# Cross-attention and FFN on one core: scores by plain float32 matmuls on 64-row array tiles, transposes one group later, Wo by halves

## The chip, the cores and the metric

The kernel runs on one core of one Trainium2 chip. Times are device microseconds (us) of one execution. A trace is one execution recorded by the profiler; its span begins with the first instruction and ends with the last, and its own time lies a little above the span.

## The reference, cut to what matters

Four sequences of 1024 rows and 256 features attend to four contexts of 77 rows; keys and values have one head of 16 features that all 16 query heads share. Everything is float32.

```
x = x + (softmax(q(ln(x)) . k(ctx) / sqrt(16)) . v(ctx)) @ Wo + bo      # per head, 16 heads of 16
x = x + relu(ln(x) @ W1 + b1) @ W2 + b2                                 # 256 -> 1024 -> 256
q = ln(x) @ Wq + bq,  k = ctx @ Wk + bk,  v = ctx @ Wv + bv
```

## The kernel before

**Tiling.** The 4096 rows go through in eight blocks of 512 rows, each four tiles of 128 rows. Block i does its attention while the FFN of block i-1 is made; blocks 2 to 6 are one loop, 0, 1 and 7 are written out. After block 7 the FFN of that block follows by itself. Every engine has its own instruction list, written by hand, with semaphores between them; there is no planner.

**Precision.** A product that must be good to float32 is made of three float32r matmuls: high by high, low by high, high by low (`mm3`, L265; `PASSES`). High parts are ScalarE evictions, low parts VectorE or GpSimd subtractions. Value products, key and value projections and transposes are plain float32 matmuls or transposes.

**Scores.** A unit is one tile of 128 rows by eight heads, eight units per block. For the scores of a unit (L289) the eight heads are two groups of four, 64 query features each. `qT` holds for each group the high part of the queries in partitions 0 to 63 and the low part in 64 to 127, all 128 partitions being the contraction; `k_cur` holds the keys of four heads (4 x 77 = 308 columns) against it, once high and once low. So a unit's scores are four float32r matmuls of 128 rows by 308 columns: two groups, each with `k_cur` high and low. The high parts are four ScalarE evictions of 64 partitions (L486), the low parts four VectorE operations (L616, `query_low`), and GpSimd makes `k_cur` with two products (L764).

**A unit on TensorE** (`transpose_unit`, L326): with an FFN behind it six matmuls of the hidden layer (`ffn_in`), then five transposes of the differences of unit k into `t_ps`, then the scores of unit k+2. VectorE takes the maxima and subtracts them, ScalarE takes the exponential, evicts the hidden layer twice, GpSimd makes its low part.

**The rest of a block** (`step`, L342). Four groups of value matmuls (L358) on two 64-column halves of the array, each group into one bank of `s_ps` (3, 2, 1, 0). Behind group `ROWS_AFTER` (1, the second) stand the transposes of the next block's normed rows into `t_ps` (L279). ScalarE takes logarithm and exponential of the denominators (L519, L522), VectorE multiplies (L672); ScalarE splits off the high part of each half of the attention (L544), VectorE the low part (L622). Then on TensorE: two tiles of the FFN's second matmul (`ffn_out`), the output projection with Wo as a whole (four tiles, two halves of the contraction, three passes each, L380), the queries of the next block, a third tile of `ffn_out`, the transposes of the second normed rows, the first scores of the next block (`scores_0`), the fourth tile, `scores_1`. In block 0 there is no FFN: queries come first, then Wo, then matmuls without use that keep TensorE's clock up (`keep_warm`). In block 7 there are no next rows: `ffn_out(0)`, Wo, `ffn_out(1)`, `ffn_out(2)`, transposes, `ffn_out(3)`.

GpSimd adds the bias `bo` to the next x (L757) behind the second normed rows of a block; only then may the next x be loaded over the old one, and VectorE's statistics of it (L583) stand between the units of the next block.

Of the kernel before, what the change touches and what calls it, by code (L numbers as in the profile page):

```python
# [65 lines left out]
def xattn_ffn(nc, x, ctx, Wq, bq, Wk, bk, Wv, bv, Wo, bo, W1, b1, W2, b2, out):  # L66
# [14 lines left out]
    with stack:  # L81
# [6 lines left out]
        bq_sb = sb("bq_sb", [GD, GROUPS])  # L88
# [8 lines left out]
        k_rep = sb("k_rep", [P, 2, NB * KEYS])  # L97
        p_mask = sb("p_mask", [P, HH])
        k_mask = sb("k_mask", [P, GH])
        k_cur = sb("k_cur", [P, 2, GH, KEYS], F32R)  # L100
# [8 lines left out]
        qT = sb("qT", [P, GROUPS, BLK], F32R)  # L109
# [67 lines left out]
        q_ps, q_hi, q_lo = sem("q_ps"), sem("q_hi"), sem("q_lo")  # L177
# [21 lines left out]
        ROWS_AFTER = 1  # L199
# [7 lines left out]
        def pair_rows(g, pair):  # L207

            row, den = (g % 2) * VM + pair * 2 * DH, pair * VM + 2 * DH
            return slice(row, row + 2 * DH), slice(den, den + 2 * DH)  # L210

# [10 lines left out]
        def _(eng):  # L222
# [7 lines left out]
            eng.dma_start(bq_sb[:, :], bq.rearrange("(g p) -> p g", p=GD), allow_slow_non_contiguous=True).then_inc(bias_loaded, 16)  # L230
# [33 lines left out]
        def _(eng):  # L264
# [49 lines left out]
            def ffn_out(t, out=None, waits=None):  # L314
# [6 lines left out]
                if out is None:  # L321
                    out = g_ps[:, t // 2, (t % 2) * D:(t % 2 + 1) * D]
                mm3(out, hidden_rows,
                    lambda b, k: w2[:, b, k, :], range(FC)).then_inc(y_ps, 1)

# [16 lines left out]
            def step(i, ffn, more, ffn_before=True):  # L342
# [34 lines left out]
                eng.wait_ge(att_lo, 2 * (i + 1))  # L377
                for tp in range(2):
                    for t in (2 * tp, 2 * tp + 1):
                        last = mm3(t_ps[:, tp, (t % 2) * D:(t % 2 + 1) * D],  # L380
                                   lambda a, c: attT[:, a, c, t * P:(t + 1) * P],
                                   lambda b, c: wo[:, b, c, :], range(KC))
                    last.then_inc(o_ps, 1)
# [17 lines left out]
            def scores_0(i):  # L401

                eng.wait_ge(q_lo, GROUPS * i + 2)
# [3 lines left out]
            def scores_1(i):  # L407
                eng.wait_ge(q_lo, GROUPS * (i + 1))
# [57 lines left out]
        def _(eng):  # L466
# [32 lines left out]
            def step(i, ffn, more):  # L499
# [14 lines left out]
                for g in range(VB):  # L514
                    eng.wait_ge(pv_ps, 4 * i + g + 1)
                    hf = g // 2
                    for pair in range(2):
                        num, den = pair_rows(g, pair)
                        nc.scalar.activation(rden[num, hf, :], s_ps[den, values_bank(g), :], ACT.Ln).then_inc(log_done, 1)  # L519
                    bank = bank_rows(g)  # L520
                    eng.wait_ge(log_done, 8 * i + 2 * (g + 1))
                    nc.scalar.activation(rden[bank, hf, :], rden[bank, hf, :], ACT.Exp, scale=-1.0).then_inc(inv_done, 1)  # L522
                    if g == 2:
                        att_high(i, 0)
                    if more and g == ROWS_AFTER:
                        rows_high(xnT, xnT_ps, xnT_hi, i + 1)
                att_high(i, 1)
                if more:
                    query_high(i + 1, 0)
                if more and not ffn:  # L530
                    query_high(i + 1, 1)
                inv_std(1, i)
                if more and ffn:
                    query_high(i + 1, 1)
# [21 lines left out]
            nc.scalar.activation(k_rep[:, HI, :].bitcast(F32R), s_ps[:, 0, 0:NB * KEYS], ACT.Identity,  # L556
# [4 lines left out]
            query_high(0, 0)  # L561
            query_high(0, 1)
# [17 lines left out]
        def _(eng):  # L580
# [30 lines left out]

            def query_low(i, groups):
                for g in groups:
                    m, j = divmod(g, 2)
                    eng.wait_ge(q_hi, GROUPS * i + g + 1)
                    nc.vector.scalar_tensor_tensor(qT[GD:P, g, :], s_ps[j * GD:(j + 1) * GD, query_bank(m), :],  # L616
                                                   bq_sb[:, g:g + 1], f(qT[0:GD, g, :]),
                                                   ALU.add, ALU.subtract).then_inc(q_lo, 1)
# [28 lines left out]
            def step(i, ffn, more):  # L647
# [20 lines left out]
                for g in range(VB):  # L668
# [6 lines left out]
                    if g == 2:  # L675
                        att_low(i, 0)
                    if more and g == ROWS_AFTER:
                        rows_low(xnT, xnT_hi, xnT_lo, i + 1)
                att_low(i, 1)
                if not ffn:  # L680
                    query_low(i + 1, (0, 1, 2))
# [4 lines left out]
                for tp in range(2):  # L686
                    eng.wait_ge(o_ps, 2 * i + tp + 1)
                    nc.vector.tensor_tensor(x2[:, 2 * tp:2 * tp + 2, :],
                                            t_ps[:, tp, :].rearrange("p (t d) -> p t d", d=D),
# [6 lines left out]
                if more:  # L696
                    query_low(i + 1, (0, 1) if ffn else (3,))
# [3 lines left out]
                if more and ffn:  # L701
                    query_low(i + 1, (2, 3))
# [24 lines left out]
            eng.wait_ge(setup_act, 2)  # L727
            nc.vector.scalar_tensor_tensor(k_rep[:, LO, :].bitcast(F32R), s_ps[:, 0, 0:NB * KEYS], bk_sb[:, :],
# [174 lines left out]
```

## Time and profile before

| | us |
|---|---|
| median of 3 runs | 414.32 (412.47 to 415.64) |
| the profiled execution: its own time | 413.71 |
| the profiled execution: its span | 412.0 |
| mean granted TensorE clock, share of full | 0.992 |
| TensorE matmuls busy | 392.9 |
| VectorE busy | 291.2 |
| ScalarE busy | 233.3 |
| GpSimd busy | 160.7 |

Engines in the rows: PE is TensorE's matmul side, PEld its weight load, DVE VectorE, ACT ScalarE, POOL GpSimd. Matmuls are pipelined: the duration of one contains its way out of the array, so what a matmul costs in a stream is the distance of two starts. L358 is line 358 of the kernel. Where a plain float32 matmul is in the program, the trace has two matmul instructions.

### The profile page before, as it was taken

What the parts mean: (1) busy time and instruction counts of PE and PEld (TensorE: products, weight loads), DVE (VectorE), ACT (ScalarE), POOL (GpSimd) and SP (SyncE); (2) the same over time, 40 slices, a digit from 0 to 9 for tenths busy, and PEclk for the clock granted to TensorE, in tenths of its full rate; (3) what the DMA queues carried; (4) which work ended last, traced back from release to release, by engine and by line L of the source; (5) the groups of instructions that cost most, each with busy time, mean ns of one, the idle gap of its engine ahead of it and who ended that gap; (6) DMA issues with size and microseconds to landing.
All of it is one profiled execution on the core that took longest, in us unless ns stands there. A gap on an engine that the chain in (4) does not pass through costs nothing.

```text
span 412.0 us, 7044 instructions
## 1 busy us (share of the span) xinstructions
PE 392.9 (95%) x2514; PEld 318.7 (77%) x2514; DVE 291.2 (71%) x567; ACT 233.3 (57%) x400; POOL 160.7 (39%) x170
## 2 busy tenths in 40 slices
PE   7978799999999999999999999999999999997997
PEld 7864588669984898759984898749985798847887
DVE  4597797488965797497965798487965797455441
ACT  2748716883469446783378445793368544781370
POOL 3663027720385026720386025830295124820120
PEclk9999899999999999999999999999999999998999
DMA  4900001000200001000200002000200000000101
GB/s 122 291 5 2 2 6 47 1 2 25 79 0 2 27 32 46 0 0 25 76 0 0 25 5 72 0 0 25 76 0 0 0 25 27 1 0 2 51 2 51
DMA packets 13303, 11.85 MB, mean 29 GB/s; under 512 B 2739, under 2 KB 13031, under 8 KB 13287
## 3 DMA queue, kind: packets, MB, share of 16 engines
q1 hardware_dynamic: 12743, 11.60, 8.9%
q8 instruction: 10, 0.16, 0.2%
q10 hardware_dynamic: 544, 0.03, 0.1%
q14 instruction: 6, 0.05, 0.0%
HBM read 7.44 MB, written 4.19 MB: 28 GB/s over the span
## 4 chain that ended last, share of the span: by engine, by line
PE 80%; DVE 9%; ACT 6%; DMA 2%; issue 2%; POOL 1%; SPq 0%; ACTq 0%; DVEq 0%; POOLq 0%
PE g_ps L271 39%; PE t_ps L336 7%; PE s_ps L293 7%; PE s_ps L271 7%; PE t_ps L271 7%; PE s_ps L358 7%; PE t_ps L279 4%; DVE s_sub L643 2%; ACT rden L519 2%; DVE y L593 1%; DVE smax L639 1%; DMA ctx_sb<-in_ctx_dram 1%; ACT hT L492 1%; ACT h_f L496 1%; DVE xn L603 1%
## 5 line engine op out<-in xcount | busy, mean ns | idle before, releaser
L271 PE MATMUL g_ps<-x2nT,w 128*128 128x512 f32 x384 | 98.8, 394 | 0.8 <-DVE x2nT L609 0.8
L785 POOL TENSOR_TENSOR hT<-h_f,hT 128x512 fp32r<-128x512 f32 x56 | 72.0, 1287 | 56.2 <-ACT h_f L496 55.1
L271 PEld LDWEIGHTS g_ps<-w,hT 128*128 128x128 f32 x672 | 78.7, 188 | 6.2 <-issue 5.7
L505 ACT ACTIVATE pT<-t_ps 128x640 f32<-128x640 f32 x60 | 42.4, 707 | 69.3 <-PE t_ps L336 68.8
L271 PE MATMUL g_ps<-w,hT 128*128 128x256 f32 x672 | 80.9, 278 | 0.0
L271 PEld LDWEIGHTS g_ps<-x2nT,w 128*128 128x128 f32 x384 | 68.6, 188 | 13.6 <-ACT h_f L496 1.5
L639 DVE TENSOR_REDUCE smax<-s_ps 128x8 f32<-128x616 f32 x64 | 50.9, 795 | 22.2 <-PE s_ps L293 21.5
L358 PE MATMUL s_ps<-pT,v_cur 128*64 128x512 f32 x256 | 58.2, 598 | 0.0
L757 POOL TENSOR_TENSOR xb<-x_sb,bo_bc 128x1024 f32<-128x1024 f32 x8 | 19.1, 2388 | 95.4 <-DVE xn L603 95.4
L643 DVE TENSOR_TENSOR s_sub<-s_ps,smax 128x616 f32<-128x616 f32 x64 | 51.2, 800 | 5.6
L672 DVE TENSOR_TENSOR att<-s_ps,rden 32x512 f32<-32x512 f32 x64 | 43.8, 684 | 12.2 <-ACT rden L522 11.0
L293 PE MATMUL s_ps<-k_cur,qT 128*128 128x308 f32 x256 | 51.1, 321 | 0.8 <-DVE qT L616 0.7
L336 PE MATMUL t_ps<-ident,s_sub 128*128 128x128 f32 x300 | 42.7, 273 | 1.6 <-DVE s_sub L643 1.6
L496 ACT ACTIVATE h_f<-g_ps,b_sb 128x512 f32<-128x512 f32 x64 | 44.0, 688 | 0.0
L336 PEld LDWEIGHTS t_ps<-ident,s_sub 128*128 128x128 f32 x300 | 36.1, 140 | 9.9 <-DVE s_sub L643 2.8
L486 ACT ACTIVATE qT<-s_ps,bq_sb 64x512 fp32r<-64x512 f32 x32 | 22.0, 686 | 34.2 <-PE s_ps L271 33.6
L358 PEld LDWEIGHTS s_ps<-pT,v_cur 128*64 128x64 f32 x256 | 17.0, 136 | 30.5 <-issue 30.5
L519 ACT ACTIVATE rden<-s_ps 32x512 f32<-32x512 f32 x64 | 37.8, 590 | 3.4 <-PE s_ps L358 1.9
L293 PEld LDWEIGHTS s_ps<-k_cur,qT 128*128 128x128 f32 x256 | 37.4, 189 | 1.1 <-DVE qT L616 1.0
L492 ACT ACTIVATE hT<-g_ps,b_sb 128x512 fp32r<-128x512 f32 x50 | 34.2, 684 | 4.8 <-PE g_ps L271 4.4
L789 POOL TENSOR_TENSOR x2b<-x,b_bc 128x256 f32<-128x256 f32 x32 | 24.8, 778 | 26.4 <-DMA out_dram<-x2b 26.4
L271 PE MATMUL t_ps<-wo,attT 128*128 128x256 f32 x192 | 28.0, 307 | 5.0 <-DVE attT L622 5.0
(80 smaller groups left out, 428.6 us busy)
## 6 DMA issues: line engine op xcount, KB each, us to landing
x_sb<-in_x_dram SPq DMA_DIRECT2D x7, 512.0 KB, 3.5
out_dram<-x2b SPq DMA_DIRECT2D x14, 256.0 KB, 2.1
w_raw<-in_L_ffn_W_dram SPq DMA_DIRECT2D x2, 1024.0 KB, 8.4
x_sb<-in_x_dram SPq DMA_DIRECT2D x2, 256.0 KB, 3.1
out_dram<-x2b SPq DMA_DIRECT2D x4, 128.0 KB, 1.7
ctx_sb<-in_ctx_dram SPq DMA_DIRECT2D x1, 308.0 KB
wq_raw<-in_L_xattn_Wq_dram SPq DMA_DIRECT2D x1, 256.0 KB, 4.7
wo_raw<-in_L_xattn_Wo_dram SPq DMA_DIRECT2D x1, 256.0 KB, 5.0
```

Source lines behind the costliest of these rows:

```text
L271: last = nc.tensor.matmul(o, lhs(a, s), rhs(b, s), start=(j == 0), stop=(j == n - 1))
L293: last = nc.tensor.matmul(s_ps[:, 2 * (u % 2) + j, 0:GROW], qT[:, 2 * hf + j, t * P:(t + 1) * P], k_cur[:, a, :, :].rearrange("p h k -> p ...
L336: last = nc.tensor.transpose(subT(ffn, k)[:, c * P:(c + 1) * P], s_sub[:, k % 2, c * P:(c + 1) * P], ident[:, :])
L358: last = nc.tensor.matmul(s_ps[pair * VM:(pair + 1) * VM, values_bank(g), :], v_cur[:, q, j, :], pT[:, g // 2, q + j, :], start=(j == 0), ...
L492: nc.scalar.activation(hT[:, HI, k, :], g_ps[:, k % 2, :], ACT.Relu, bias=b1_sb[:, k:k + 1]).then_inc(h_hi, 1)
L496: nc.scalar.activation(h_f[:, k % 2, :], g_ps[:, k % 2, :], ACT.Relu, bias=b1_sb[:, k:k + 1]).then_inc(hf_done, 1)
L505: nc.scalar.activation(pT[:, hf, :, t * P:(t + 1) * P], src, ACT.Exp, scale=SCALE).then_inc(e_done, 1)
L519: nc.scalar.activation(rden[num, hf, :], s_ps[den, values_bank(g), :], ACT.Ln).then_inc(log_done, 1)
L639: nc.vector.tensor_reduce(max_of(k), scores_of(k), AX.X, ALU.max).then_inc(max_done, 1)
L643: nc.vector.tensor_tensor(s_sub[:, k % 2, 0:SROW].rearrange("p (j h k) -> p j h k", j=2, k=KEYS), scores_of(k), max_of(k).unsqueeze(3).bro ...
L672: nc.vector.tensor_tensor(att[row, g // 2, :], s_ps[pair * VM:pair * VM + 2 * DH, values_bank(g), :], rden[row, g // 2, :], ALU.mult).then ...
L785: nc.gpsimd.tensor_tensor(hT[:, LO, k, :], h_f[:, k % 2, :], f(hT[:, HI, k, :]), ALU.subtract).then_inc(h_lo, 1)
```

## The change

It has four parts.

1. Scores: `qT` keeps each query whole, two groups stacked in the 128 partitions; `k_cur` keeps each key once. A unit's scores are two plain float32 matmuls, one on partitions 0 to 63 and one on 64 to 127, each into a bank of its own. The low parts of queries and keys are no longer made; the queries are evicted by two ScalarE operations of 128 partitions.
2. `ROWS_AFTER` is 2: the transposes of the next rows stand behind the third group of value matmuls, and the evictions and splits of both follow that order. The high part of the first attention half is made behind all four groups, but in block 7 between the logarithms and the exponential of the last; its low part behind the products of the fourth group, in block 7 of the third.
3. In block 0 and block 7 Wo is applied by halves of the contraction (`output_half`): four tiles with the first half, which waits for that half of the attention alone, then four with the second, each tile in a bank of its own. In block 7 three of eight steps of `ffn_out(2)` stand between the halves, the other five behind `ffn_out(1)`.
4. In block 0 the useless matmuls wait for the first sum and go to `t_ps`, as `g_ps` now holds two tiles of Wo's result.

```diff
-        qT = sb("qT", [P, GROUPS, BLK], F32R)
+        qT = sb("qT", [P, KC, BLK])
-        ROWS_AFTER = 1
+        ROWS_AFTER = 2
+        SPLIT_K = 3
             def scores(u):
                 hf, t = divmod(u, NT)
                 for j in range(2):
-                    for a in (HI, LO):
-                        last = nc.tensor.matmul(s_ps[:, 2 * (u % 2) + j, 0:GROW],
-                                                qT[:, 2 * hf + j, t * P:(t + 1) * P],
-                                                k_cur[:, a, :, :].rearrange("p h k -> p (h k)"),
-                                                start=(a == HI), stop=(a == LO))
+                    rows = slice(j * GD, (j + 1) * GD)
+                    last = nc.tensor.matmul(s_ps[:, 2 * (u % 2) + j, 0:GROW], qT[rows, hf, t * P:(t + 1) * P],
+                                            k_cur[rows, :, :].rearrange("p h k -> p (h k)"), start=True, stop=True)
                 last.then_inc(score_ps, 1)
...
+            def output_half(i, c, ffn):
+                eng.wait_ge(att_lo, 2 * i + c + 1)
+                for t in range(NT):
+                    for a, b in PASSES:
+                        last = nc.tensor.matmul(block_out(ffn, False, t // 2)[:, t % 2, :],
+                                                attT[:, a, c, t * P:(t + 1) * P], wo[:, b, c, :],
+                                                start=(c == 0 and a == b), stop=(c == KC - 1 and b == LO))
+                    if c == KC - 1 and t % 2 == 1:
+                        last.then_inc(o_ps, 1)
...
+                    else:
+                        eng.wait_ge(e_done, 8 * (i + 1))
+                        output_half(i, 0, ffn)
+                if not ffn:
+                    output_half(i, 0, ffn)
+                    output_half(i, 1, ffn)
+                elif more:
...
+                else:
+                    ffn_out_part(2, 0, SPLIT_K)
+                    output_half(i, 1, ffn)
                 if not ffn:
                     scores_0(i + 1)
-                    keep_warm(WARM_ROWS2)
+                    eng.wait_ge(x2_done, 1)
+                    keep_warm(WARM_ROWS2, t_ps)
...
                 else:
                     ffn_out(1)
-                    ffn_out(2)
+                    ffn_out_part(2, SPLIT_K, FC).then_inc(y_ps, 1)
...
-            def query_high(i, m):
+            def query_rows(i, m):
                 eng.wait_ge(q_ps, 2 * i + m + 1)
-                for j in range(2):
-                    nc.scalar.activation(qT[0:GD, 2 * m + j, :], s_ps[j * GD:(j + 1) * GD, query_bank(m), :], ACT.Identity,
-                                         bias=bq_sb[:, 2 * m + j:2 * m + j + 1]).then_inc(q_hi, 1)
+                nc.scalar.activation(qT[:, m, :], s_ps[:, query_bank(m), :], ACT.Identity,
+                                     bias=bq_sb[:, m:m + 1]).then_inc(q_made, 1)
...
-            def query_low(i, groups):
...
-                for a in (HI, LO):
-                    last = nc.gpsimd.tensor_tensor(
-                        k_cur[:, a, :, :], k_rep[:, a, bass.ds(b * KEYS, KEYS)].unsqueeze(1).broadcast_to([P, GH, KEYS]),
-                        k_mask[:, :].unsqueeze(2).broadcast_to([P, GH, KEYS]), ALU.mult)
+                nc.gpsimd.tensor_tensor(
+                    k_cur[:, :, :], k_rep[:, bass.ds(b * KEYS, KEYS)].unsqueeze(1).broadcast_to([P, GH, KEYS]),
+                    k_mask[:, :].unsqueeze(2).broadcast_to([P, GH, KEYS]), ALU.mult).then_inc(k_ready, 1)
```

## Rows read from the trace of the kernel before

**Rows 1.** The page, busy time: us, share of the span, instructions of each engine.

```profile
PE 392.9 (95%) x2514; PEld 318.7 (77%) x2514; DVE 291.2 (71%) x567; ACT 233.3 (57%) x400; POOL 160.7 (39%) x170
```

**Rows 2.** Stretch table, seven units: stretch, length, busy per engine, granted clock, DMA.

```profile
153.96:171.20 17.24, 17.24 (x105) 15.09 (x104) 13.04 (x23) 10.41 (x17) 11.61 (x12) 1.00 0.11 39
```

**Rows 3.** Timeline of a unit's end: start, length, instruction, count, idle before and releaser.

```profile
155.51 0.38 PE L336 MATMUL t_ps<-ident,s_sub 128*128 128x128 f32 x2
...
156.29 0.39 PE L271 MATMUL g_ps<-x2nT,w 128*128 128x512 f32 x1
```

**Rows 4.** Timeline, the key projection in the prologue and what follows it.

```profile
11.41 0.82 PEld L431 LDWEIGHTS s_ps<-ctxT,wk_rep 128*128 128x128 f32 x4
...
11.52 1.20 PE L431 MATMUL s_ps<-ctxT,wk_rep 128*128 128x308 f32 x4
12.56 0.25 PE L436 MATMUL s_ps<-wv_sb,ctxT 128*77 128x16 f32 x2
```

**Rows 5.** Timeline, into and out of the value matmuls of block 3.

```profile
172.43 0.27 PE L336 MATMUL t_ps<-ident,s_sub 128*128 128x128 f32 x1
172.63 0.65 PE L358 MATMUL s_ps<-pT,v_cur 128*64 128x512 f32 x2
...
173.97 0.14 PEld L358 LDWEIGHTS s_ps<-pT,v_cur 128*64 128x64 f32 x2 [0.29 <-issue]
174.40 0.14 PEld L358 LDWEIGHTS s_ps<-pT,v_cur 128*64 128x64 f32 x2 [0.29 <-issue]
...
181.26 0.60 PE L358 MATMUL s_ps<-pT,v_cur 128*64 128x512 f32 x2
181.79 0.39 PE L271 MATMUL g_ps<-w,hT 128*128 128x256 f32 x1
```

**Rows 6.** Timeline, the transposes of the next block's rows.

```profile
176.87 1.41 PE L279 MATMUL t_ps<-ident,xn 128*128 128x128 f32 x8 [0.58 <-DVE xn L603]
```

**Rows 7.** Timeline, the chain of the attention up to the output projection, steady block.

```profile
180.19 1.21 ACT L519 ACTIVATE rden<-s_ps 32x512 f32<-32x512 f32 x2 [0.28 <-PE s_ps L358]
...
181.97 0.62 ACT L544 ACTIVATE attT<-att 128x512 fp32r<-128x512 f32 x1
...
182.61 1.20 ACT L519 ACTIVATE rden<-s_ps 32x512 f32<-32x512 f32 x2
...
186.61 0.69 DVE L622 TENSOR_TENSOR attT<-att,attT 128x512 fp32r<-128x512 f32 x1 [0.70 <-ACT attT L544]
187.36 3.13 PE L271 MATMUL t_ps<-wo,attT 128*128 128x256 f32 x24
```

**Rows 8.** Block 0 and its successor: timeline, and the stretch table for 48.60 to 52.00.

```profile
43.26 3.04 PE L271 MATMUL s_ps<-xnT,wq 128*128 128x512 f32 x12
...
48.44 4.61 PE L271 MATMUL t_ps<-wo,attT 128*128 128x256 f32 x24 [2.14 <-DVE attT L622]
...
48.60:52.00 3.40, 3.40 (x17) 3.40 (x17) 2.69 (x5) 1.76 (x3) 0.00 (x0) 0.50 0.00 0
...
56.40 1.38 DVE L603 TENSOR_SCALAR xn<-x,mv,istd 128x256 f32<-128x256 f32 x4
...
63.88 0.75 DVE L583 BATCH_NORM_STATS2 st<-x_sb 128x6 f32<-128x256 f32 x2 [1.51 <-DMA x_sb<-in_x_dram]
...
66.28 0.53 PEld L336 LDWEIGHTS t_ps<-ident,s_sub 128*128 128x128 f32 x5 [0.47 <-DVE s_sub L643]
```

**Rows 9.** Timeline, block 7 from its output projection to its last transposes.

```profile
372.87 4.63 PE L271 MATMUL t_ps<-wo,attT 128*128 128x256 f32 x24 [2.90 <-DVE attT L622]
...
377.33 5.61 PE L271 MATMUL g_ps<-w,hT 128*128 128x256 f32 x48
...
380.63 1.38 DVE L603 TENSOR_SCALAR xn<-x,mv,istd 128x256 f32<-128x256 f32 x4
...
382.78 1.04 PE L279 MATMUL t_ps<-ident,xn 128*128 128x128 f32 x8
```

**Rows 10.** Timeline, the prologue's first maximum.

```profile
19.28 0.80 DVE L639 TENSOR_REDUCE smax<-s_ps 128x8 f32<-128x616 f32 x1
```

More of the change, by code:

```diff
@@ L210, in pair_rows, with block_out @@
             return slice(row, row + 2 * DH), slice(den, den + 2 * DH)
+        def block_out(ffn, more, tp):
+            if ffn and more:
+                return t_ps[:, tp, :].rearrange("p (t d) -> p t d", d=D)
+            return (t_ps, s_ps[:, 2:4, :] if ffn else g_ps)[tp][:, :, 0:D]
         def values_bank(g):
@@ L324, in ffn_out, with ffn_out_part @@
                     lambda b, k: w2[:, b, k, :], range(FC)).then_inc(y_ps, 1)
+            def ffn_out_part(t, lo, hi):
+                for k in range(lo, hi):
+                    for a, b in PASSES:
+                        last = nc.tensor.matmul(g_ps[:, t // 2, (t % 2) * D:(t % 2 + 1) * D],
+                                                hT[:, a, k, t * P:(t + 1) * P], w2[:, b, k, :],
+                                                start=(k == 0 and a == b), stop=(k == FC - 1 and b == LO))
+                return last
+            def output_half(i, c, ffn):
+                eng.wait_ge(att_lo, 2 * i + c + 1)
+                for t in range(NT):
+                    for a, b in PASSES:
+                        last = nc.tensor.matmul(block_out(ffn, False, t // 2)[:, t % 2, :],
[3 more added lines that the diff above has]
+                        last.then_inc(o_ps, 1)
             def transpose_unit(i, k, ffn):
@@ L376, in step @@
                         eng.wait_ge(xnT_lo, 2 * (i + 2))
[L377 to L383, printed above, removed]
+                    else:
[5 more added lines that the diff above has]
+                elif more:
+                    eng.wait_ge(att_lo, 2 * (i + 1))
+                    for tp in range(2):
+                        for t in (2 * tp, 2 * tp + 1):
+                            last = mm3(block_out(ffn, more, tp)[:, t % 2, :],
+                                       lambda a, c: attT[:, a, c, t * P:(t + 1) * P],
+                                       lambda b, c: wo[:, b, c, :], range(KC))
+                        last.then_inc(o_ps, 1)
+                else:
+                    ffn_out_part(2, 0, SPLIT_K)
+                    output_half(i, 1, ffn)
                 if not ffn:
                     scores_0(i + 1)
-                    keep_warm(WARM_ROWS2)
+                    eng.wait_ge(x2_done, 1)
+                    keep_warm(WARM_ROWS2, t_ps)
                 elif more:
@@ L407, in scores_1 @@
             def scores_1(i):
[L408 removed]
+                eng.wait_ge(q_made, KC * (i + 1))
                 scores(1)
@@ L519, in step @@
                         nc.scalar.activation(rden[num, hf, :], s_ps[den, values_bank(g), :], ACT.Ln).then_inc(log_done, 1)
+                    if not more and g == VB - 1:
+                        att_high(i, 0)
                     bank = bank_rows(g)
@@ L674, in step @@
                                                 rden[row, g // 2, :], ALU.mult).then_inc(att_done, 1)
-                    if g == 2:
-                        att_low(i, 0)
                     if more and g == ROWS_AFTER:
                         rows_low(xnT, xnT_hi, xnT_lo, i + 1)
+                    if g == (VB - 1 if more else VB - 2):
+                        att_low(i, 0)
                 att_low(i, 1)
-                if not ffn:
-                    query_low(i + 1, (0, 1, 2))
                 if ffn:
@@ L688, in step @@
                     nc.vector.tensor_tensor(x2[:, 2 * tp:2 * tp + 2, :],
-                                            t_ps[:, tp, :].rearrange("p (t d) -> p t d", d=D),
+                                            block_out(ffn, more, tp),
                                             xb[:, 2 * tp:2 * tp + 2, :], ALU.add).then_inc(x2_done, 1)
@@ L700, in step @@
                     maximum(i + 1, 0)
-                if more and ffn:
-                    query_low(i + 1, (2, 3))
                 if ffn and not more:
@@ L733, in _ @@
                                     bv_bc[:, :].unsqueeze(1).broadcast_to([KEYS, NB, DH]), ALU.add).then_inc(v_made, 1)
-            eng.wait_ge(bias_loaded, 32)
-            query_low(0, range(GROUPS))
             maximum(0, 0)
```

42 lines of the change are left out of this document (15 added, 27 removed).

## The prediction

> **What bounds the kernel now.** I read the page first: TensorE is busy 95% of the span, no other engine more than 71% [rows 1]. A busy TensorE need not be the limit everywhere, so I took the busy times of a stretch: in seven consecutive units of a steady block TensorE has no idle time at all, while VectorE is busy 13.04 of 17.24 us and ScalarE 10.41 [rows 2]. A unit there is six FFN matmuls, five transposes of the differences and four score matmuls, about 2.46 us without a gap. Whatever lengthens TensorE's part of a unit lengthens the block; whatever shortens VectorE, ScalarE or GpSimd there does nothing. Outside the units TensorE stands still in few places: 0.58 us per block before the transposes of the next rows [rows 6], and 2.14 and 2.90 us before the output projection of the first and of the last block, after which the projection runs slowly [rows 8, 9].
>
> **Scores, now.** Transposes follow each other by 0.11 us, so the last one starts at 155.62, one after the 155.51 of the row; the next FFN matmul starts at 156.29, 0.67 us later [rows 3]. In the 0.56 us that the transpose's own streaming leaves are four matmuls of 308 columns, 0.14 each. Nothing is lost at the seams.
>
> **Scores, after.** A plain float32 matmul is two instructions in the trace, and each streams slowly: the four of the key projection, also 308 columns wide on the whole array, take 1.04 us together (11.52 to 12.56), 0.26 each [rows 4]. So the change has four passes of 0.26 where there were four of 0.14, and only comes out even if the two 64-row halves work side by side. No 64-row matmul is in the trace. The nearest rows are the value matmuls on two 64-column halves: two start together at 172.63, and later pairs follow by 0.43 us (173.97, 174.40) [rows 5]. One such pass of 512 columns is 0.26 x 512/308 = 0.43 us, so two halves do run side by side. I take that for rows: two rounds of 0.26.
>
> The seams are the other part. Between the last full transpose (172.43) and the first load of a half-array weight (172.63) lie 0.20 us, of which the transpose streams 0.11: about 0.09 is lost, and then the load stands in the open. On the way out the last pair starts at 181.26 and the next full-array load at 181.79, 0.53 less the 0.43 of streaming: 0.10 again, and again a bare load [rows 5]. A load of 128 plain columns shows as 0.11 (11.41 to 11.52) [rows 4]. So a unit's scores become 0.20 + 0.11 + 0.26 + 0.26 + 0.10 + 0.11 = 1.04 us against 0.67: **0.37 us more**. The Trainium skill, TensorEngine Tiling (Array Packing), section Key Properties, says that a change of tiling mode drains TensorE; this speaks against the change, in whose units the mode would switch twice. The column halves here agree with it (0.09 and 0.10 us); no row here shows it for row halves. Without that rule's drain the scores would come to 0.85 us and the sum below to 412 instead of 422.
>
> Bounds of this price: below, neither drain nor bare load, 2 x 0.26 against 4 x 0.14, -0.04 us; above, halves one after the other, 0.52 more, 0.89 us. I take 0.37 because rows 5 are a switch of the same kind between the same neighbours. Between them lies 0.48, if the loads of the two halves come one behind the other.
>
> How often it counts: blocks 1 to 7 issue six scores each inside their units (42), and blocks 1 to 6 issue the first two of the next block between full-array work (12): 54 x 0.37 = **+20.0 us**. The other ten (block 0's eight and the two that it issues for block 1) lie beside VectorE's maxima and subtractions, which pace block 0, or beside evictions: I take 0, at worst 10 x 0.37 = 3.7.
>
> **Queries and keys.** Two ScalarE evictions of 128 partitions instead of four of 64, no VectorE low parts, one GpSimd key product instead of two. In steady blocks this lies beside a TensorE that waits for none of it [rows 2]: 0, and if that cover went, the late one would be the normed rows' transposes. In the prologue the first maximum stands behind the four low parts and starts at 19.28 [rows 10]; the scores that it reads, at the new price, I put at about 18.85: **-0.4 us**.
>
> **Transposes one group later.** Now TensorE does two groups of value matmuls, idles 0.58 us for the normed rows, transposes at their pace (1.41 us) and does two more groups: 172.43 to 181.79, 9.36 us [rows 5, 6]. With three groups first (12 rounds of 0.43, 5.15) the rows are there in time: 0.25 (drain and a short load), 5.15, 0.15, seven transposes 0.76, 0.25, 1.72, 0.10, together 8.4 us, 0.98 less. The output projection must come earlier too, and it starts right behind the low part of the attention (186.61 to 187.30, projection at 187.36) [rows 7]. The chain before that: ScalarE's logarithms of the third group waited 0.28, and those of the fourth stood behind a 0.62 copy of the first attention half, up to 182.61 [rows 7]. The change puts that copy behind them, and the evictions of the transposed rows swap places with the third group. What the copy then precedes, VectorE's first low part, runs while ScalarE copies the second half. So the chain moves forward about 0.84, a little less than TensorE: blocks 1 to 6, 6 x 0.84 = **-5.0 us**.
>
> **Block 0.** The queries (now at 43.26, 3.04 us) come later, at about 44.6, since the rows are transposed and evicted later, and run into the place where TensorE idled; the halves of the projection follow, at about 47.4 to 50.2 if the clock stays up. Now it starts at 48.44 and takes 4.61 us, with the granted clock at 0.50 (1.2 GHz) from 48.60 to 52.00 [rows 8]; the same 24 matmuls show 3.13 us in a steady block [rows 7]. The sums and statistics behind it set the normed rows, now at 56.40; I get about 54.5, 1.9 earlier. Block 1's start hangs on this: GpSimd's bias sum, the load of the next x, and the statistics that keep VectorE until 63.88; TensorE's 0.47 us wait that follows at 66.28 [rows 8] disappears behind longer units. **-2.4 us**.
>
> **Last block.** The chain of logarithms, products and splits is as long as before, so the second half of the projection starts at 372.87, as the whole does now; but the first half and three eighths of an FFN output are done by then, in the idle 2.90 us, so the clock should hold and 12 matmuls end at about 374.3, not 24 at 377.4 [rows 9]. FFN output costs 5.45/48 = 0.114 per matmul (377.33 to 382.78); the 39 that are left end at 378.7. The normed rows started 3.13 after the whole projection's end (377.50 to 380.63) [rows 9]; of that the first sum and its statistics were already done, which now come 0.85 late, so about 378.5, the last row at 379.9. The last transposes thus end at about 380.1 instead of 383.55: **-3.5 us**.
>
> **Sum.** The profiled execution took 413.71 us (span 412.0), 0.6 under the median 414.32. 413.7 + 20.0 - 0.4 - 5.0 - 2.4 - 3.5 = **422.4 us**.
>
> **Rivals.**
> 1. *The switch is cheap for row halves.* All other parts together give 11.3 us, over 54 scores 0.21 us each: below that price the change wins. If drains and loads both hide, the price is about 0 and the time 402; if the loads alone hide, 0.37 - 0.22 = 0.15, and 410.5. Against it: rows 5 show drain and load bare, both ways.
> 2. *The halves run one after the other.* 54 x 0.89 = 48 us: 450. Against it: the pairs in rows 5.
> 3. *The loads of the two halves queue.* 54 x 0.48 = 26: 428. In rows 5 a pair starts together, but its loads are of 64 columns each, into different columns.
> 4. *The halves of Wo don't fill the idle time*: the clock falls again in the first and in the last block (about 1.6 us each): 424 to 426.
>
> **Chances.** My forecast, with prices from 0.31 to 0.42 and gains from 9 to 13 us, 0.58 (417 to 426); rival 1, 0.18; rival 2, 0.06; rival 3, 0.10; rival 4, 0.08. The range leaves out rival 2 and the cheap end of rival 1: 406 to 430. A measurement of this kernel can tell about 1% (4.1 us) from no change. Slower by over 1% (above 418.5): nine tenths of my forecast and rivals 2 to 4 whole, 0.76, of which I keep 0.68, as the main price is by analogy; within 1% 0.18, faster 0.14.
>
> **What would show it.** In the changed profile: score passes of 308 columns in pairs that start together, two rounds 0.26 apart; 0.20 from the last transpose to the first load and 0.36 from the last pair to the FFN's load; a unit of about 2.83 us with TensorE still never idle; no wait before the transposes of the next rows; granted clock 1.00 through both projections; the last transposes 3.5 us nearer to the last value matmuls. A unit of 2.5 us would refute the switch price, one of 3.3 the working side by side, and idle TensorE inside units would mean that another engine has become late.

## The result, and the profile after

Changed, the kernel takes **421.52 us** (median of 4 runs, 421.46 to 423.61) beside 413.89 of the kernel before in the same comparison: ratio 1.0195, 95% interval 1.0144 to 1.0246. It became slower, by 7.6 us; 422.4 was predicted, 0.9 above. The profiled execution took 421.58 us, its span is 419.9 us.

The page after: busy us, share of the span and instructions of each engine; the granted clock in 40 slices, in tenths.

```profile
PE 408.8 (97%) x2514; PEld 301.5 (72%) x2514; DVE 267.8 (64%) x534; ACT 223.1 (53%) x384; POOL 155.0 (37%) x162
PEclk9999999999999999999999999999999999999999
```

Against [rows 1], VectorE, ScalarE and GpSimd have less to do, and only TensorE's matmul side has more, 15.9 us: the engine that bounds the kernel paid. The stretch table of seven units of a steady block (columns as in [rows 2]) shows that TensorE still never stands still there: 19.90 us of 19.90, 2.84 a unit, where it was 17.24 of 17.24, 2.46 a unit.

```profile
154.00:173.90 19.90, 19.90 (x107) 14.04 (x107) 12.18 (x22) 11.34 (x19) 12.49 (x12) 1.00 0.04 13
```

**One unit's end.** Timeline of TensorE (start, length, engine, line, operation, out<-in, count, idle before and releaser), matmuls and loads. The last of the five transposes starts at 155.19.

```profile
154.75 0.71 PE L362 MATMUL t_ps<-ident,s_sub 128*128 128x128 f32 x5
155.39 0.79 PE L301 MATMUL s_ps<-k_cur,qT 64*128 64x308 f32 x4
155.75 0.43 PE L301 MATMUL s_ps<-k_cur,qT 64*128 64x308 f32 x2
156.11 1.66 PE L279 MATMUL g_ps<-x2nT,w 128*128 128x512 f32 x6
...
155.39 0.30 PEld L301 LDWEIGHTS s_ps<-k_cur,qT 64*128 64x128 f32 x4 [0.17 <-issue]
156.11 1.22 PEld L279 LDWEIGHTS g_ps<-x2nT,w 128*128 128x128 f32 x6 [0.42 <-issue]
```

The third row is the second round of the scores of the second row: two halves start 7 ns apart at 155.39, two more at 155.75. Both loads have a gap before them that no other engine releases ("issue"): into the half-array weights 0.20 us from the last transpose's start to the load; then 0.36 to the second round, 0.11 of load and 0.26 of streaming; then 0.36 to the FFN's load, 0.26 of streaming and 0.10 in which nothing streams; then that load, 0.10, in the open, since the FFN's second matmul follows the first by 0.335 and later ones by 0.232. Together 1.03 us from the last transpose to the place where the FFN matmul could have started at once; it was 0.67 [rows 3]. The 0.09 to 0.10 us in which nothing streams, on the way in and on the way out, is called the drain below.

**The rest of a steady block.** TensorE from the last unit on, and ScalarE from the fourth group's logarithms on.

```profile
174.40 5.37 PE L384 MATMUL s_ps<-pT,v_cur 128*64 128x512 f32 x24
179.70 1.09 PE L287 MATMUL t_ps<-ident,xn 128*128 128x128 f32 x8
180.72 1.94 PE L384 MATMUL s_ps<-pT,v_cur 128*64 128x512 f32 x8
182.59 5.93 PE L279 MATMUL g_ps<-w,hT 128*128 128x256 f32 x48
188.35 0.84 PE L279 MATMUL t_ps<-wo,attT 128*128 128x256 f32 x5
...
183.59 1.21 ACT L555 ACTIVATE rden<-s_ps 32x512 f32<-32x512 f32 x2
184.83 0.63 ACT L560 ACTIVATE rden<-rden 64x512 f32<-64x512 f32 x1
185.49 0.63 ACT L582 ACTIVATE attT<-att 128x512 fp32r<-128x512 f32 x1
186.93 0.64 ACT L582 ACTIVATE attT<-att 128x512 fp32r<-128x512 f32 x1 [0.81 <-DVE att L702]
```

From the last transpose at 174.20 the stage is through at 182.59: 8.39 us where it took 9.36 [rows 5, 6], and the 0.58 us of waiting for the normed rows is gone. The copy of the first attention half now stands behind the logarithms of the fourth group, and the projection starts 14.15 us behind the last transpose instead of 14.93 [rows 5, 7].

**First and last block.** TensorE in block 0, then in block 7.

```profile
42.05 3.06 PE L279 MATMUL s_ps<-xnT,wq 128*128 128x512 f32 x12 [1.53 <-DVE xnT L647]
44.95 0.88 PE L346 MATMUL t_ps<-wo,attT 128*128 128x256 f32 x6
...
47.08 0.87 PE L346 MATMUL g_ps<-wo,attT 128*128 128x256 f32 x6
...
381.14 0.95 PE L346 MATMUL t_ps<-wo,attT 128*128 128x256 f32 x6 [0.28 <-DVE attT L652]
...
382.64 1.22 PE L336 MATMUL g_ps<-w,hT 128*128 128x256 f32 x9
383.87 0.98 PE L346 MATMUL t_ps<-wo,attT 128*128 128x256 f32 x6
...
389.99 1.31 PE L287 MATMUL t_ps<-ident,xn 128*128 128x128 f32 x8
391.06 1.19 PE L279 MATMUL g_ps<-w,hT 128*128 128x256 f32 x8
```

The halves stand without a gap behind the queries in block 0, and around part of an FFN output in block 7; where TensorE waited 2.14 and 2.90 us [rows 8, 9] it waits 0 and 0.28; in block 0 it now waits 1.53 ahead of the queries. The granted clock is 1.00 in both places (42 to 52 and 380 to 390), where it fell to 0.50 before.

**Where the 7.9 us of span went.** A block's mark is the start of the last transpose ahead of its value matmuls, 0.20 us before the first of these (31.41, 75.96, 370.54 us after; 34.04, 78.66, 359.74 before).

| stretch | before | after | difference | predicted |
|---|---|---|---|---|
| start to key projection | 11.52 | 9.27 | -2.25 | 0 |
| key projection to block 0's mark | 22.52 | 22.14 | -0.38 | -0.4 |
| block 0's mark to block 1's | 44.62 | 44.55 | -0.07 | 6 x 0.37 - 2.4 = -0.2 |
| block 1's to block 7's, six blocks | 281.08 | 294.58 | +13.50 | 6 x (8 x 0.37 - 0.84) = +12.7 |
| block 7's mark to the end | 52.24 | 49.31 | -2.93 | -3.5 |

The first line, the largest miss, is of a stretch whose TensorE work the change leaves as it was; from the key projection on the changed kernel is 10.1 us slower, not 7.9. TensorE in the prologue, before and then after:

```profile
7.61 2.85 PE L414 MATMUL g_ps<-ident 128*128 128x128 f32 x12
10.25 1.43 PE L279 MATMUL t_ps<-ident,xn 128*128 128x128 f32 x8
```

```profile
7.01 1.55 PE L451 MATMUL g_ps<-ident 128*128 128x128 f32 x12
8.39 1.04 PE L287 MATMUL t_ps<-ident,xn 128*128 128x128 f32 x8
9.27 1.20 PE L468 MATMUL s_ps<-ctxT,wk_rep 128*128 128x308 f32 x4
```

The same twelve matmuls without use follow each other by 0.213 us before and by 0.112 after, about twice the pace, and everything behind them moves up. The stretch table prints a granted clock of 1.00 for both there, but the traces' records of it begin only at 11.05 us before and at 4.66 after, and it is there that the distances shrink, from 0.213 to 0.11. One trace has a record of the clock at the slow pace: with the scores alone (first experiment), a stretch of its prologue, last columns granted clock and DMA,

```profile
8.45:11.80 3.35, 3.35 (x18) 3.35 (x17) 0.81 (x2) 0.87 (x2) 0.00 (x0) 0.50 0.59 158
```

the last of these twelve matmuls are 0.213 apart again. By this the slow pace is that of the granted clock 0.50 (1.2 GHz), and the changed kernel's execution had the full clock 6.4 us earlier.

### The profile page after: what moved, and what is told of

The parts are those of the page before. It is cut to its first block, busy times and chain, and to the rows that moved or that the text cites. A ratio compares the mean times of both kernels' runs of the same rounds, so it can differ in the third digit from the quotient of the medians.

```text
span 419.9 us, 6962 instructions
## 1 busy us (share of the span) xinstructions
PE 408.8 (97%) x2514; PEld 301.5 (72%) x2514; DVE 267.8 (64%) x534; ACT 223.1 (53%) x384; POOL 155.0 (37%) x162
## 4 chain that ended last, share of the span: by engine, by line
PE 87%; ACT 4%; SPq 3%; DVE 3%; DMA 1%; issue 1%; DVEq 0%
PE g_ps L279 42%; PE s_ps L384 11%; PE s_ps L301 9%; PE t_ps L362 7%; PE s_ps L279 7%; PE t_ps L279 4%; PE t_ps L287 3%; ACT rden L555 2%; SPq L244 1%; DMA x_sb<-in_x_dram 1%; DVE s_sub L673 1%; ACT rden L560 1%; PE t_ps L451 1%; SPq L236 1%; PE t_ps L346 1%; DVE smax L669 1%
## 5 line engine op out<-in xcount | busy, mean ns | idle before, releaser
L279 PE MATMUL g_ps<-x2nT,w 128*128 128x512 f32 x384 | 104.4, 409 | 0.7 <-DVE x2nT L647 0.7
L279 PEld LDWEIGHTS g_ps<-x2nT,w 128*128 128x128 f32 x384 | 67.3, 188 | 34.0 <-issue 21.2
L301 PE MATMUL s_ps<-k_cur,qT 64*128 64x308 f32 x256 | 50.2, 470 | 0.0
L631 DVE SCALAR_TENSOR_TENSOR y<-rstd 128x4 f32<-128x4 f32 x16 | 7.8, 490 | 34.2 <-ACT rstd L513 34.2
L522 ACT ACTIVATE qT<-s_ps,bq_sb 128x512 f32<-128x512 f32 x16 | 11.0, 687 | 34.2 <-PE s_ps L279 34.0
L301 PEld LDWEIGHTS s_ps<-k_cur,qT 64*128 64x128 f32 x256 | 19.3, 184 | 10.4 <-issue 9.3
```

What stands on the lines that cost most here:

```text
L279: last = nc.tensor.matmul(o, lhs(a, s), rhs(b, s), start=(j == 0), stop=(j == n - 1))
L301: last = nc.tensor.matmul(s_ps[:, 2 * (u % 2) + j, 0:GROW], qT[rows, hf, t * P:(t + 1) * P], k_cur[rows, :, :].rearrange("p h k -> p (h k) ...
```

## The experiments

**Theory**: the change costs TensorE 0.37 us for each score whose neighbours use the whole array, most of it at the two switches, and everything else in it gains. **Rivals**: the slow streaming is the cost, the halves gain nothing and the switches take nearly nothing (then plain float32 would cost the same on the whole array, and a single pass on the halves little); the smaller buffers, whose neighbours moved to other addresses, slow the FFN's matmuls; the early prologue is the change's.

**The scores alone, on the kernel before.**

```diff
-        qT = sb("qT", [P, GROUPS, BLK], F32R)
+        qT = sb("qT", [P, KC, BLK])
...
+                    rows = slice(j * GD, (j + 1) * GD)
+                    last = nc.tensor.matmul(s_ps[:, 2 * (u % 2) + j, 0:GROW], qT[rows, hf, t * P:(t + 1) * P],
...
```

> The kernel before with the scores' part of the change alone. My theory (two rounds of 0.26 us and two seams, 1.03 us from the last transpose to the FFN's streaming against 0.67, 54 times on TensorE's chain): 414 + 20 - 0.4 = 433 to 434 us, units of 2.85 us without idle time. The rival that the scores' part costs little and another part is what made the kernel slower: under 420.

433.64 us (430.57 to 434.62) beside 412.33, ratio 1.0502 (1.0452 to 1.0552). A steady block takes 49.95 us, 3.12 more, 0.39 for each of its eight scores: 0.36 at the scores themselves, the rest mostly in the FFN's output matmuls, which follow each other by 0.118 us here and by 0.113 in the kernel before. The first part alone loses 21 us.

**All the rest, scores as before.** The changed kernel with the first part undone.

```diff
-        qT = sb("qT", [P, KC, BLK])
+        qT = sb("qT", [P, GROUPS, BLK], F32R)
...
+                    for a in (HI, LO):
+                        last = nc.tensor.matmul(s_ps[:, 2 * (u % 2) + j, 0:GROW],
+                                                qT[:, 2 * hf + j, t * P:(t + 1) * P],
...
```

> The changed kernel with the scores, queries and keys as before: transposes one group later and Wo by halves alone. My theory: units back at 2.47 us, the other parts' 5.0 + 2.4 + 3.5 us stay: about 403 us, 2.6% under the kernel before. The rival that the gains come from queries and keys kept whole: about 414, the halves would be worth nothing without them.

405.00 us (402.46 to 405.89) beside 412.33, ratio 0.9814 (0.9771 to 0.9857): **this version beats both kernels**. Block 46.06 (-0.78), block 0 to block 1 -1.9, block 7's mark to the end -3.4.

The two parts' medians add up to +14 us, and the change measured +7.6. Most of the gap stands ahead of the key projection, which started at 11.81 and 12.85 in these two traces. From its start to the end the spans are 400.5 us before, 421.1 with the scores alone, 391.0 with the rest alone and 410.6 changed: +20.6 and -9.5 against +10.1, so there the parts add up within 1.1 us.

**Halves of Wo alone**, the transposes back behind the second group; against the run with all the rest:

```diff
-        ROWS_AFTER = 2
+        ROWS_AFTER = 1
```

> The kernel before with Wo by halves alone: scores, queries, keys and the place of the transposes as before. From the traces by stage: -1.9 us between the value matmuls of block 0 and of block 1, -3.4 behind those of block 7, together about 407 to 408 against 413; the steady blocks back at 46.8 us. If the halves gain only together with the later transposes (which move the queries into the idle time): less than half of the 1.9 in block 0.

408.11 us (406.95 to 410.34) beside 412.99, ratio 0.9889 (0.9859 to 0.9918). The block is that of the kernel before, 46.82, with its wait for the rows:

```profile
173.39 1.41 PE L287 MATMUL t_ps<-ident,xn 128*128 128x128 f32 x8 [0.57 <-DVE xn L644]
```

Block 0 to 1 is 1.77 shorter, the last block 3.0: so the halves are worth 4.8 us, at the two ends, and the order of the transposes 0.75 in each steady block.

**Plain float32 on the whole array**, each group's keys with zeros in the other group's rows, so that the whole array stays one tile; against the changed kernel:

```diff
-        k_cur = sb("k_cur", [P, GH, KEYS])
+        k_cur = sb("k_cur", [P, 2, GH, KEYS])
...
-                    rows = slice(j * GD, (j + 1) * GD)
-                    last = nc.tensor.matmul(s_ps[:, 2 * (u % 2) + j, 0:GROW], qT[rows, hf, t * P:(t + 1) * P],
-                                            k_cur[rows, :, :].rearrange("p h k -> p (h k)"), start=True, stop=True)
+                    last = nc.tensor.matmul(s_ps[:, 2 * (u % 2) + j, 0:GROW], qT[:, hf, t * P:(t + 1) * P],
+                                            k_cur[:, j, :, :].rearrange("p h k -> p (h k)"), start=True, stop=True)
...
```

> The changed kernel with the same plain float32 scores on the whole array: both matmuls take all 128 partitions, and the keys of the other group's rows are zero. No change of tiling mode, but four passes one after the other: 4 x 0.26 = 1.04 behind the last transpose's 0.11, 1.15 us against 1.03 with the halves. My theory: 54 x 0.12 = 6.5 us more than the changed kernel, about 428. If the halves did not run side by side, leaving them would save both seams: 0.4 x 54 = 22 us less, about 400.

428.71 us (428.61 to 431.27) beside 412.33, ratio 1.0427 (1.0387 to 1.0468). Timeline of a unit's end:

```profile
157.45 0.71 PE L361 MATMUL t_ps<-ident,s_sub 128*128 128x128 f32 x5
157.89 0.82 PEld L300 LDWEIGHTS s_ps<-k_cur,qT 128*128 128x128 f32 x4
158.00 1.20 PE L300 MATMUL s_ps<-k_cur,qT 128*128 128x308 f32 x4
158.78 0.68 PEld L279 LDWEIGHTS g_ps<-x2nT,w 128*128 128x128 f32 x3
```

The load starts with the last transpose, at 157.89, and the FFN's load with the last score pass, at 158.78: no "issue" gap, no bare load, though these matmuls are plain float32 too: gap and bare load belong to the change between whole array and halves. But four passes of 0.26 stand behind each other: 0.11 + 1.04 = 1.15 us against the halves' 1.03. So the halves do run side by side and save more than their switches cost; both lose to float32r's 0.67. That part of the rival falls; the next run takes the other.

**One pass on the halves.** Keys and queries rounded to float32r, half the streaming, the same switches. The low parts of keys and queries are left out of the scores. Against the changed kernel:

```diff
-        k_cur = sb("k_cur", [P, GH, KEYS])
+        k_cur = sb("k_cur", [P, GH, KEYS], F32R)
...
-        qT = sb("qT", [P, KC, BLK])
+        qT = sb("qT", [P, KC, BLK], F32R)
```

> The changed kernel with queries and keys rounded to float32r: each score matmul is one pass on its 64-row half, and the low parts are left out of the scores. It prices the seams alone: 0.20 + 0.11 + 0.14 + 0.10 + 0.11 = 0.66 us behind the last transpose, as good as the four full-array passes without a seam (0.67). My theory: about 402, the time of the kernel with the other parts alone less the prologue's low parts, although a unit has one round of half-array passes instead of four full ones. If seams were free here: 0.47 us and about 391.

404.14 us (403.69 to 404.79) beside 412.99, ratio 0.9797 (0.9754 to 0.984). Timeline of a unit's end:

```profile
151.87 0.71 PE L362 MATMUL t_ps<-ident,s_sub 128*128 128x128 f32 x5
152.51 0.41 PE L301 MATMUL s_ps<-k_cur,qT 64*128 64x308 f32 x2
152.85 1.65 PE L279 MATMUL g_ps<-x2nT,w 128*128 128x512 f32 x6
```

One round of 0.14 is all that streams, and still 0.20 us pass from the last transpose (152.31) to the pair and 0.34 from the pair to the FFN's load; with 0.10 for that load, 0.64 us, against 0.67 with four float32r passes on the whole array. So the way in and out costs about as much as three passes of 308 columns. The block agrees, 46.02 against 46.06, though not as cleanly: the FFN's output matmuls are 0.118 apart here and 0.113 there, and TensorE waits 0.17 for the projection there and not here. The time is not one of the same computation, and in block 0 the granted clock stood at 0.50 from 23.0 to 36.5 us, as it did in no trace of the changed kernel.

**Two units' scores together**, one excursion to the halves for two; against the changed kernel:

```diff
-                if k + 2 < UNITS:
+                if not ffn and k + 2 < UNITS:
                     scores(k + 2)
+                if ffn and k % 2 == 1 and k + 2 < UNITS:
+                    scores(k + 1)
+                    scores(k + 2)
```

> The changed kernel with the scores of two units issued together in every second unit, so that a pair of units switches the mode once: 1.56 + 0.11 us instead of 2 x 1.03, 0.39 less per pair, 21 pairs in blocks 1 to 7. My theory, that the price stands at the switch and not at the matmuls: up to 8.2 us less, 413 to 415, with some of it given back where VectorE gets two units' scores at once (about 0.2 us in the units that also have statistics). If the price belongs to the matmuls themselves: 421.5 or, with VectorE late, slower.

416.63 us (414.98 to 418.48) beside 412.99, ratio 1.0094 (1.0067 to 1.0121): less gained than expected. The timeline of TensorE gives the reason only in part:

```profile
158.06 0.71 PE L362 MATMUL t_ps<-ident,s_sub 128*128 128x128 f32 x5
158.69 1.31 PE L301 MATMUL s_ps<-k_cur,qT 64*128 64x308 f32 x8
159.93 1.66 PE L279 MATMUL g_ps<-x2nT,w 128*128 128x512 f32 x6
```

Four rounds follow by 0.36, 0.26, 0.26, and the FFN's load starts at 159.93: 1.55 us for two scores, as worked out (1.56), not 2 x 1.03. But VectorE's work for both units now starts behind the pair, at 159.53, and where the next x's statistics stand in between (161.15), the second difference ends at 163.50 and the transposes wait for it: these two units take 5.55 us, the next two, without statistics, 5.33. A block takes 48.20, 0.89 less, not 1.17. The switch is the cost, as the theory has it; even halved, it doesn't bring the kernel back to 412.99.

**The addresses of before.** Padding behind the smaller buffers, so that all others lie where they lay.

```diff
+        sb("pad_k", [P, 304])
...
+        sb("pad_c", [P, 304])
...
+        sb("pad_q", [P, KC * BLK])
```

> The changed kernel with unused buffers in the places that smaller keys and queries left, so that every buffer lies at the address it had before. The trace of the changed kernel shows the FFN output matmuls 0.118 apart where the kernel before has 0.113, and FFN input 0.232 for 0.229. If the addresses make that: 0.113 again and 417 to 418 us. If something else does (the order of work): 0.118 and 421.5.

422.66 us (421.84 to 425.19) beside 412.33, ratio 1.0278 (1.0235 to 1.0321). The 417 to 418 of the address theory didn't come. TensorE in a steady block, padded and then as changed: an FFN output of 24 matmuls and what follows it.

```profile
200.01 3.00 PE L282 MATMUL g_ps<-w,hT 128*128 128x256 f32 x24
202.94 0.79 PE L304 MATMUL s_ps<-k_cur,qT 64*128 64x308 f32 x4
```

```profile
198.59 3.10 PE L279 MATMUL g_ps<-w,hT 128*128 128x256 f32 x24
201.61 0.79 PE L301 MATMUL s_ps<-k_cur,qT 64*128 64x308 f32 x4
```

2.93 us against 3.02: 0.113 per matmul again instead of 0.118. Over the FFN outputs of a block that is 0.4 us. Yet the block is only 0.09 shorter (49.00), 0.5 us in six. Half of the 0.4 goes ahead of the projection: it follows the last FFN matmul by 0.29 us here and by 0.12 as changed, because TensorE now waits for the low part of the attention, and it starts 14.14 us behind the last transpose, 14.15 as changed. The hidden layer's matmuls (0.233 apart, 0.232 as changed) and the projection's take another 0.1. The time was not under the changed kernel's because the key projection started at 11.09 in this trace, not at 9.27.

**The changed kernel once more**, not a line different.

> The changed kernel once more, not a line different, to see what of the 2.6 us by which it reached the first block's value matmuls earlier belongs to the change. Theory: when the key projection starts (9.27 us in the changed kernel's first trace, 11.52 in the kernel before, 9.2 to 12.9 in the experiments' traces) differs from execution to execution with when the granted clock rises, so this trace shows a start anywhere from 9 to 13 us, with the time to block 0's value matmuls moved by as much, while key projection to first maximum (6.98), the steady blocks (49.09 each) and the score unit (1.03) stay as they were within 0.05 us each. Rival: the early start is the change's own, through the smaller buffers: again 9.27 within 0.2. The spacing of the FFN's matmuls tells a second thing: 0.118 again would tie it to the program, 0.113 to the execution.

423.23 us (one run; before 412.54 in its comparison), span 421.5. TensorE in the prologue and at a unit's end:

```profile
7.67 2.79 PE L451 MATMUL g_ps<-ident 128*128 128x128 f32 x12
10.30 1.04 PE L287 MATMUL t_ps<-ident,xn 128*128 128x128 f32 x8
11.18 1.20 PE L468 MATMUL s_ps<-ctxT,wk_rep 128*128 128x308 f32 x4
...
156.43 0.71 PE L362 MATMUL t_ps<-ident,s_sub 128*128 128x128 f32 x5
157.06 0.79 PE L301 MATMUL s_ps<-k_cur,qT 64*128 64x308 f32 x4
```

Here the twelve matmuls run at the slow pace, as before the change, the record of the granted clock begins at 10.28 us, and the key projection starts 1.91 us later than in the first trace of the same program. From it to the first maximum pass 6.98 us as in that trace, a block takes 49.07 to 49.15; the span is 1.6 longer. So the early start is the execution's, not the change's. Only when the pace rises differs; over all traces of these kernels the key projection starts between 9.2 and 12.9. The FFN's 0.118 are there again in the steady blocks.

**Two more orders for the best version.** In both, scores as before and, in blocks 1 to 6, two of eight steps of an FFN output ahead of the projection, where TensorE still waits 0.17; in the second also ScalarE's root of the variance ahead of its query evictions and VectorE's query low parts behind the normed rows.

```diff
                 elif more:
+                    ffn_out_part(2, 0, 2)
                     eng.wait_ge(att_lo, 2 * (i + 1))
...
                     queries()
-                    ffn_out(2)
+                    ffn_out_part(2, 2, FC).then_inc(y_ps, 1)
```

The second order against the first:

```diff
-                if more:
-                    query_high(i + 1, 0)
                 if more and not ffn:
+                    query_high(i + 1, 0)
                     query_high(i + 1, 1)
                 inv_std(1, i)
                 if more and ffn:
+                    query_high(i + 1, 0)
                     query_high(i + 1, 1)
...
-                if more:
-                    query_low(i + 1, (0, 1) if ffn else (3,))
+                if more and not ffn:
+                    query_low(i + 1, (3,))
                 normed(1, xn2, x2, xn2_done, i)
...
                 if more and ffn:
-                    query_low(i + 1, (2, 3))
+                    query_low(i + 1, (0, 1, 2, 3))
```

> The kernel with the other parts alone, and in blocks 1 to 6 two of eight steps of the third FFN output tile ahead of the output projection. In its trace the projection waits about 0.19 us per block for the last low part of the attention; six matmuls (0.68 us) that have to be done anyway cover that. My theory: 6 x 0.19 = 1.1 us less, blocks of 45.9 instead of 46.1 us, about 403 to 404. If the later projection makes the second normed rows late: no gain, TensorE waiting before their transposes.

> The changed kernel with the scores of the kernel before, two eighths of an FFN output tile ahead of the output projection in blocks 1 to 6, and in those blocks ScalarE's root of the second half's variance ahead of its query evictions, VectorE's query low parts behind the normed rows. Without that last order the transposes of the second normed rows were paced by VectorE (1.14 instead of 0.77 us) and a block took 46.23. Theory: with both waits gone a steady block takes 45.85 to 45.95, 0.15 to 0.2 less than with neither, about 1 us in six blocks: 403 us. Rival: the query low parts, now the last thing before the next block's first scores, become late, TensorE waits there instead, and a block takes 46.1 or more: 404.5 to 406.

404.11 us (403.32 to 405.09) beside 412.99, ratio 0.9788 (0.9743 to 0.9832), and 405.81 (404.64 to 407.73) beside 412.54, ratio 0.9829 (0.979 to 0.9868): neither can be told from the 0.9814 without them. TensorE at the second rows' transposes, first order and then second:

```profile
192.07 1.41 PE L287 MATMUL t_ps<-ident,xn 128*128 128x128 f32 x8
193.23 0.81 PE L301 MATMUL s_ps<-k_cur,qT 128*128 128x308 f32 x4
```

```profile
193.91 1.03 PE L287 MATMUL t_ps<-ident,xn 128*128 128x128 f32 x8
195.26 0.83 PE L301 MATMUL s_ps<-k_cur,qT 128*128 128x308 f32 x4 [0.32 <-DVE qT L658]
```

In the first the wait before the projection is gone, but the transposes come at VectorE's pace, 1.16 us instead of 0.79; in the second they run through, and TensorE waits 0.32 for the query low parts. Blocks take 46.23 and 46.43, not under 46.06. The chain through VectorE is as long as TensorE's there; the rival of both came true.

## Why the prediction was right, and where it was not

**Right: what bounds.** TensorE has no idle time in the units, and the work taken from VectorE, ScalarE and GpSimd gave nothing there.

**Right: the price of the switch**, read off the value matmuls [rows 5], a switch by columns, for one by rows: 0.20 from the last transpose to the load, a drain of 0.10 on the way out, both loads bare, 1.03 us where 1.04 stood, unit 2.84 where about 2.83 stood. The Trainium skill, TensorEngine Tiling (Array Packing), Key Properties, has the drain at a change of mode; the trace agrees, for rows now too, with 0.09 to 0.10 us each way. The same section of the Trainium skill has it that tiles work in parallel; the trace agrees: the two halves start 7 ns apart. Rivals 1 to 3 fell: a cheap switch by the one-pass kernel, halves behind each other and queued loads by the unit's rows.

**Right: the transposes**, value stage 8.39 us where 8.4 stood; the projection comes 0.78 earlier, not 0.84. That TensorE is there first and waits for the attention's low part came out in the padded kernel and in the one with all the rest (0.17 us); in the changed one the 48 FFN matmuls ahead of the projection, 0.118 apart, fill that wait. **Right: the halves fill the idle time** and the clock holds; rival 4 fell. The query rows took 42.05 to 44.95 and the halves 44.95 to 47.8, where 44.6 and 47.4 to 50.2 stood, shifted by the early start: behind block 0's mark the queries come 1.4 us later than before, and 1.3 was forecast. Block 1's start came out as well: the statistics of the next x start 2.1 us earlier behind that mark (59.11 us, 63.88 before), and TensorE no longer waits behind them. The prediction misread one row there: 63.88 in [rows 8] is where the first statistics start, behind a wait of 1.51 us for x, and not where VectorE is done with them.

**Mis-sized: the last block**, -2.9 instead of -3.5. Up to the FFN matmul behind the last transposes it gained 3.3 where 3.45 stood (20.52 us from block 7's mark, 23.83 before): the 39 FFN matmuls ahead of these transposes are 0.118 apart and not at the 0.114 that the sum took from [rows 9]. Another 0.4 went behind them, in the last FFN's 96 output matmuls (0.118 apart, 0.113 before), for which the sum had no term.

**Mis-sized: the steady block.** +2.25 us, not +2.12. Three terms moved: the scores cost 0.36 and not 0.37, 0.1 less in a block; the projection came 0.78 earlier and not 0.84; and the two FFN output tiles behind it, 48 matmuls 0.118 apart instead of 0.113, took about 0.2 more, for which no term stood. Together that makes about 2.3. Over six blocks the miss is +0.8.

**Missed: the prologue.** The term was -0.4. The first maximum follows the key projection 0.78 sooner, but block 0's units, whose scores were priced at 0, gave 0.40 back in the first trace and 0.18 in the second; that the sum is -0.38 is partly luck. And the start of the key projection, for which no term stood, differed by 2.25 between the two kernels' traces, of which 1.91 came back with the changed kernel's second execution.

So the total agrees better than its parts, and that is luck: without the early start the profiled execution would have come to 423.8 us (the second one came to 423.23), 1.4 over the forecast; the median of this comparison lies 0.9 under it.

## What to carry to other kernels

Before moving matmuls onto array tiles in the midst of full-array work, count the switches: one in and out cost 0.40 us here (two drains of 0.09 to 0.10, two loads of 0.10 to 0.11 in the open), about as much as three float32r passes of 308 columns. Tiled work costs less in one stretch: 1.55 us for two units' scores together, 2.06 apart. When a change of several parts makes no gain, take it apart: here one part lost 21 us and hid the 7 that the others won.

## What was not expected of the hardware

**Two spacings.** The same FFN matmuls of 256 columns follow each other by 0.113 us in some programs and by 0.118 in others, while the transposes of the differences are 0.109 apart in all. In the steady blocks it is 0.113 before, in the padded kernel, in the one with all the rest and in the one with the halves alone, and 0.118 in the changed kernel, twice, and in the one with the scores alone. The padding points to addresses, but the kernel with the halves alone, whose buffers lie where they lay before, has 0.118 in a stretch of its last block. And 24 such matmuls of block 7 in the changed kernel, first execution and second, differ too:

```profile
385.40 2.99 PE L279 MATMUL g_ps<-w,hT 128*128 128x256 f32 x24
```

```profile
387.05 2.88 PE L279 MATMUL g_ps<-w,hT 128*128 128x256 f32 x24
```

They are 0.118 and 0.113 apart, so the spacing isn't the program's alone. The cause is open.

**The pace of the prologue.** In both traces of the changed kernel TensorE's matmuls start out at the same times, from 1.63 us on, 0.213 apart (128 columns). Full pace comes at 4.7 us in the first and after 10 in the second, where each trace's record of the granted clock begins. What decides it no run here shows; it makes 2 us of a run's time, a quarter of what this change does.
